# Experts' loops: gate transposes and normalised-row transposes moved from the head of a group into its middle

## The edit

In both loops the gates of group i + 1 are turned behind the third tile of group i instead of at the head of group i + 1, and ScalarE keeps them behind the far half of that tile. In the first loop the normalised rows of group i - 2 are turned behind the second tile of group i instead of ahead of its first, ScalarE keeps them behind the far half of the second tile instead of the first, and their products for the mixer follow the fourth tile instead of the third. No instruction is added or removed.

```diff
         @block.tensor
         def _(pe):
-            def late(i):
-                group_turn(nc, pe, follow, i, gw.xn[:, i % 2, :], TURN, k.ident, 1)
-
-            for i in range(GROUPS):
-                par = i % 2
+            def turn_gates(i):
                 if i:
                     pe.wait_ge(g_kept, i)
                 for c in range(4):
                     at = (i * 4 + c) * E
                     last = nc.tensor.transpose(GT[0:E, c * P:(c + 1) * P], b.gate8[:, at:at + E], k.ident[:, :])
                 last.then_inc(g_turned, 1)
-                if follow and i >= 2:
-                    late(i - 2)
+
+            def late(i):
+                group_turn(nc, pe, follow, i, gw.xn[:, i % 2, :], TURN, k.ident, 1)
+
+            for i in range(GROUPS):
+                par = i % 2
+                if i == 0:
+                    turn_gates(0)
                 for c in range(4):
...
-                    if c == 2 and follow and i >= 2:
+                    if c == 1 and follow and i >= 2:
+                        late(i - 2)
+                    if c == 2 and i + 1 < GROUPS:
+                        turn_gates(i + 1)
+                    if c == 3 and follow and i >= 2:
                         group_products(nc, pe, follow, i - 2, follow.W, k.XNT, EIGHT)
...
         @block.scalar
         def _(act):
-            for i in range(GROUPS):
-                par = i % 2
+            def keep_gates(i):
                 act.wait_ge(g_turned, i + 1)
                 if i >= 2:
                     act.wait_ge(bias_made, i - 1)
-                nc.scalar.activation(gt[par][:, :], GT[0:E, :], ACT.Copy).then_inc(g_kept, 1)
+                nc.scalar.activation(gt[i % 2][:, :], GT[0:E, :], ACT.Copy).then_inc(g_kept, 1)
+
+            for i in range(GROUPS):
+                if i == 0:
+                    keep_gates(0)
                 for c in range(4):
...
-                    if c == 0 and follow and i >= 2:
+                    if c == 1 and follow and i >= 2:
                         group_keep(nc, act, follow, i - 2, TURN, k.XNT)
+                    if c == 2 and i + 1 < GROUPS:
+                        keep_gates(i + 1)
```

## The computation

```python
x = x + attn_a(layernorm(x)); x = x + ffn(layernorm(x)); x = x + attn_b(layernorm(x)); x = x + ffn(layernorm(x))

def ffn(x, wg, W, b):                  # H = 128, E = 8 experts, T = 4096 tokens, C = T // E
    xt = x.reshape(T, H)
    probs = softmax(xt @ wg)
    idx = argmax(probs)
    mask = one_hot(idx, E)
    locations = cumsum(mask, axis=0) - mask
    mask = mask * (locations < C)
    gate = sum(probs * mask, axis=-1)
    # dispatch and combine are one-hot in token, expert and place, so a token's row is:
    # gate[t] * (xt[t] @ W[e].T + b[e]), for its expert e, or 0 where the expert is full
```

## Where the time went without the edit

| | |
|---|---|
| median of 3 runs | 2978.61 us (2976.66 to 2992.16) |
| profiled execution | 2989.87 us, span 2988.0 us, mean granted clock 0.917 |
| TensorE busy (PE) | 2555.0 us, 86% |
| VectorE busy (DVE) | 2633.9 us, 88% |
| ScalarE busy (ACT) | 2087.5 us, 70% |
| GpSimd busy (POOL) | 2273.3 us, 76% |
| first experts' loop | about 2357 to 2480 us of the span |
| second experts' loop | about 2907 to 2988 us of the span |

### One profiled run, no edit

The page is one execution under the profiler, slowest core; times in us unless marked ns, Lnnn a source line. Parts: engine busy times, 40 slices in busy tenths (PEclk is TensorE's granted clock), DMA queues, the critical chain, the costliest instruction groups (busy, mean ns, idle before and its releaser), DMA issues. The chain is left out here.

```text
span 2988.0 us, 55735 instructions
## 1 busy us (share of the span) xinstructions
PE 2555.0 (86%) x16480; PEld 1495.8 (50%) x16480; DVE 2633.9 (88%) x6567; ACT 2087.5 (70%) x6347; POOL 2273.3 (76%) x2876
## 2 busy tenths in 40 slices
PE   5888888888888888888988888888887786889868
PEld 3444444444444444444444444444444445777754
DVE  7999999999999999999999999999998354655537
ACT  4788888888888888888887888888887253222325
POOL 5899999989999999999999999999998242222205
PEclk7899999999999999999999999999999786655569
DMA  4444444444444444444444444444442000000000
GB/s 130 117 121 118 123 121 120 120 121 121 120 122 119 122 119 124 119 121 119 122 119 121 121 123 118 122 122 120 124 121 82 1 1 15 8 4 4 1 1 29
DMA packets 368965, 281.82 MB, mean 94 GB/s; under 512 B 27726, under 2 KB 366744, under 8 KB 368664
## 3 DMA queue, kind: packets, MB, share of 16 engines
q1 hardware_dynamic: 367736, 276.16, 33.1%
q10 hardware_dynamic: 928, 2.10, 0.2%
HBM read 139.48 MB, written 136.58 MB: 92 GB/s over the span
## 5 line engine op out<-in xcount | busy, mean ns | idle before, releaser
L969 DVE MAX8 top<-work 128x8 f32<-128x512 f32 x1536 | 995.3, 701 | 0.0
L978 DVE MATCH_REPLACE8 work<-top,work 128x512 f32<-128x512 f32 x1024 | 695.7, 698 | 0.0
L1055 POOL TENSOR_TENSOR scores<-scores,cut 128x512 f32<-128x512 f32 x512 | 642.0, 1276 | 0.0
L588 PE MATMUL bank<-probs_t,u 128*64 128x512 f32 x2048 | 473.3, 604 | 11.3 <-ACT u L824 1.4
L1047 POOL TENSOR_SCALAR cut<-scores,minus_max_and_least 128x512 f32<-128x512 f32 x512 | 354.2, 692 | 46.9
L876 ACT ACTIVATE probs_of_tile<-scores,minus_max_and_least 128x512 f32<-128x512 f32 x512 | 376.3, 767 | 13.1 <-POOL scores L1055 13.1
L1068 POOL TENSOR_SCALAR probs_of_tile<-probs_of_tile,inverse 128x512 f32<-128x512 f32 x512 | 349.4, 693 | 26.9 <-DVE inverse L935 1.4
L978 DVE MATCH_REPLACE8 work<-top,scores 128x512 f32<-128x512 f32 x512 | 347.8, 698 | 0.0
L966 DVE MAX8 top<-scores 128x8 f32<-128x512 f32 x512 | 330.8, 699 | 1.8 <-ACT scores L817 1.5
L1051 POOL TENSOR_SCALAR cut<-cut 128x512 f32<-128x512 f32 x512 | 305.7, 613 | 21.5
L795 ACT ACTIVATE band<-band 128x129 f32<-128x129 f32 x512 | 155.2, 304 | 224.5 <-DMA band<-probs_scratch 224.2
(11 more groups left out here) (269 smaller groups left out, 5089.4 us busy)
## 6 DMA issues: line engine op xcount, KB each, us to landing
probs_scratch<-probs_of_tile SPq DMA_DIRECT2D x256, 256.0 KB, 2.5
band<-probs_scratch SPq DMA_DIRECT2D x256, 256.0 KB, 3.2
rel_scratch<-rel SPq DMA_DIRECT2D x256, 254.0 KB, 3.1
relj<-rel_scratch SPq DMA_DIRECT2D x256, 128.0 KB, 2.3
relj<-rel_scratch SPq DMA_DIRECT2D x512, 64.0 KB, 2.5
stream<-in_L_attn_a_x SPq DMA_DIRECT2D x4, 512.0 KB, 8.3
mixer_xs<-stream_normed_t SPq DMA_DIRECT2D x8, 256.0 KB, 2.7
out_stream<-stream SPq DMA_DIRECT2D x8, 256.0 KB, 2.3
```

The source lines that it names most:

```text
L588: last = nc.tensor.matmul(U[HEADS[h], lo:hi], lhs, pt[mpar][:, h, jt, lo:hi], start=(jt == 0 and lo == 0), stop=(jt == NT - 1 and step > 0))
L969: nc.vector.max(top[q][:, h, 8 * rnd:8 * rnd + 8], work[:, h, :]).then_inc(s.next_tops, 1)
L978: nc.vector.match_replace(out=work[:, h, :], in_to_replace=top[q][:, h, 8 * rnd:8 * rnd + 8], in_values=sc[Tc][:, h, :] if rnd == 0 else w ...
L1055: nc.gpsimd.tensor_tensor(sc[Tc][:, h, :], sc[Tc][:, h, :], cut[:, h, :], ALU.add).then_inc(s.masked, 1)
```

## A guess before measuring

The prediction took TensorE to bound both experts' loops; in the first, 15.8 us of waits, six times 1.5 us of slow clock and a bit more for the longest-wait group made 26 us, giving 2952 us, range 2944 to 2963.

## Timing with the edit

The edit saved 1.2% of the run time.

| | before | with the change |
|---|---|---|
| median | 2977.64 us (4 runs) | 2944.41 us (4 runs, 2941.12 to 2954.46) |
| the same pair, timed again later | 2975.75 us (11 runs) | 2942.13 us (6 runs, 2939.19 to 2954.21) |
| span of the profiled execution | 2988.0 us | 2945.2 us |

The ratio is 0.9884 (95% interval 0.9844 to 0.9924), and 0.9888 (0.9867 to 0.9909) when timed again: faster by 33.2 and 33.6 us.

What follows compares the result with a forecast made beforehand.

Steps and rivals of the forecast that it cites:

- The second loop: Second experts' loop: nothing left to win, TensorE end to end at 8.59 us a group; gate transposes' 0.44 us only moves.
- The stage behind the first loop: Tail behind the first loop's last group: the last rows' chain is latency, so its time stays.
- the slow clock: First loop, first tile behind each wait: 3.24 us instead of 1.72; six times 1.5 us goes.
- the waits: First loop, ahead of a group's first tile: TensorE's 15.8 us of waiting for group_xn in six groups goes.
- a bit more: First loop, group with the longest wait: some gain beyond the 1.5 us of slow clock, no size of its own given.
- small slips: First loop, a group after the change: small losses raise TensorE's 9.8 us of work to 10.2 us.
- turned and kept one group ahead: First loop, gates after the change: transposed and copied one group early; transposes cost only their own 0.44 us.
- The strongest counter-case: First loop: later group_xn makes TensorE wait behind the second tile, clock stays low, 2980 us; no chance of its own given.
- there or nearly so: First loop, behind the second tile: rows turned some 4.5 us later, group_xn 2.6 to 4.2 us behind the gate transposes.

## Afterwards

### Why the prediction had the cause right and the gain too small

**Cause of the gain.** The kernel became 33 us faster (2977.6 to 2944.4 us, ratio 0.9884, interval 0.9844 to 0.9924). The main cause, worth 29.4 us, is that TensorE no longer waits in the first experts' loop and no longer runs slowly behind the waits: the loop took 107.7 and 107.8 us in two traces before, and 78.4 and 77.6 in two with the change. Ahead of a group's first tile TensorE waited for group_xn, the normalised rows that ScalarE makes, 15.8 us in six groups. Now it transposes them behind the second tile, when they are just ready in the third group and have been ready for 0.64 to 1.73 us in the five behind it, and the profile has it busy in all of the loop's 78.36 us.

**The second loop.** The prediction gave the second experts' loop no gain, since TensorE is its bound from end to end and the transposes only change place. It took 80.43 us before and 80.53 after. The stage behind the first loop, where the last rows are turned, was forecast to stay too, and took 20.57 and 20.74 us.

**Waits and clock.** The prediction named both: 15.8 us of waits, and the slow tile behind each. This was shown apart: with the wait filled by products that nothing uses, the waiting time stayed, the kernel took 2964.4 us (ratio 0.9944, 0.9916 to 0.9972) and the loop 11.5 us less than before. That part is clock. The other 17.9 us, by difference (29.4 less 11.5), is mainly TensorE's idle time at the head of the group. The Trainium skill, page "TensorE: Matmul & The Clock Gate", section "Part 1: The HAM clock gate", has the array fall to half of its clock (1.2 GHz) when it is idle and come back to 2.4 GHz when it is busy. The trace agrees, with a granted clock of 0.50 in products behind the longest wait and of 1.00 over the groups with the waits gone.

**Where the sum was too small.** The forecast was a gain of 26 us and a time of 2952 us. The step that failed is the size of its two terms, the slow clock and the waits: 10 and 15.8 us by the forecast, 11.5 and 17.9 in the runs. So the loop gained 29.4 us where the forecast had 26; the medians' further 4 us are taken up below.

- The slow clock was priced at six times 1.5 us and "a bit more" for the group with the longest wait, some 10 us to reach the sum of 26; it measured 11.5. In that group the slow stretch did not end with the first tile. The kernel before, windows of TensorE over the biases and the next two tiles there:

```profile
2384.75:2386.75 2.00, 2.00 (x9) 0.50 0.00 0
2386.75:2393.12 6.37, 6.37 (x9) 0.55 0.02 4
```

  They take 1.08 and about 3.5 us at full clock, so 3.8 us more were lost there, while another group lost nothing: its first tile took 1.88 us in the timeline, as at full clock. Six equal losses and a bit were the wrong form, though the errors in part cancel.
- The waits were taken from the profile's list of waits, 15.8 us. Between the gates' transposes (0.44 us a group, by the chain of waits) and the rows' TensorE did nothing for 4.36 us once and 2.47 to 2.48 five times, 16.7 us. The list gives less because it counts from the products' modelled ends (0.60 us for the same four transposes). The remaining 1.2 us to 17.9 were not taken apart.
- The forecast also put a group at 9.8 us of work, and at 10.2 with small slips; the groups took 9.92. The slips didn't come.

**What the forecast passed over.** It priced the gate transposes at their own 0.44 us and said of the gates only that they are turned and kept one group ahead; it gave no price to leaving them where they were. In the first loop their place matters: with the rows already moved, moving the gates too takes the loop from 97.3 to 78.4 us. With only the rows moved the loop took 97.3 us and the kernel 2970.0 (ratio 0.9976, 0.9955 to 0.9997): ScalarE has the copy of the gates, which the bias products need, behind group_xn in its program. TensorE waited for this copy ahead of the biases, 10.6 us in six groups, with one tile behind such a wait at a clock of 0.59. With only the gates moved the kernel took 2980.6 us (1.001, 0.9992 to 1.0027), and TensorE waited 18.4 us for group_xn. The parts alone shorten the loop by 10.5 and 2.7 us, both together by 29.4, and the 2.7 us are fewer slow products and not shorter waits. The forecast didn't work this out, and it is luck that its sum wasn't touched by it: the change moves both. The Trainium skill, page "PSUM — Partial Sum Buffer", section "Engine vs sequencer instructions", calls ScalarE's queue strictly first in, first out. The trace agrees: with only the rows moved the gates were turned by 2418.65 us, and their copy started at 2421.27, right behind group_xn's four instructions that began at 2419.72.

**The strongest counter-case.** It had group_xn come so much later behind shorter groups that TensorE would wait in the middle of the group. In the first group with rows it was at the edge: the transposes started 0.05 us behind group_xn's end, as they do behind a real wait, and some 0.1 us was lost (the tile ahead took 1.92 us instead of 1.82). The forecast, that group_xn would be there or nearly so, holds for this group too. Behind it the slack was 0.64 us, then 0.94 to 1.73 in the last four groups of about 9.92 us, so the shorter groups didn't use it up.

**What stays open.** The medians differ by 33.2 and 33.6 us, about 4 more than the loop. In the first pair of traces the only other stage that moves by more than 2 us is the mixer. It took 422.3 and 406.0 us in two traces before, 410.3 and 419.8 in two with the change, long at a clock of 0.61 and short at 0.65. Its code is the same in all kernels, and in three more, each with a part of the change or with the filler products, it took 405.3, 411.5 and 403.0 us. So the traces don't show that the change shortens it. With the mixer's time taken off, the two traces before are 28.5 to 33.1 us longer than the two with the change, 30.8 in the mean. The means of the runs differ by 34.6 us in the first timing (4 and 4 runs) and by 31.1 in the second (11 and 6), so part of the 4 us may be scatter; both intervals (0.9844 to 0.9924, 0.9867 to 0.9909) hold 29.4 us. Whether anything beyond the loop is the change's isn't shown.

### What to carry to other kernels

A transpose of something that another engine delivers belongs where TensorE has other work ahead of it, and the place is read from the producer's end in the trace: here 4.8 us of a tile, biases and a tile (2385.14 to 2389.94) cover it and leave 0.64 us in that group, but nothing in the group before it. So look at every group, and not at one. Look also at what stands behind the same producer in the other engine's program; moving one of two consumers only moves the wait to the other (15.8 us for group_xn became 10.6 for the gates). A short wait of TensorE can be charged twice, once as idle time and once in slow products behind it. The second part is measured by filling the wait with products nobody uses: here 11.5 of the loop's 29.4 us.

### What the runs showed of the hardware

- Waits of 1.5 us can be enough for slow products: with only the rows moved, the tile behind a wait of 1.52 us took 3.23 us at a granted clock of 0.59, where 1.72 is usual. Behind one of 1.53 us, 13 us later, the same tile took 2.69 us in the timeline, and two others of 1.53 us cost nothing (1.98 us in the timeline, at a clock of 1.00). In the kernel before, one first tile behind a wait of 2.32 us took 1.88, and with only the gates moved two behind waits of 2.75 and 2.76 us did, at no loss. The cost of a wait isn't the same each time.
- Two of GpSimd's instructions grew with the change. Over the six groups its stream addition took 1264 ns in the mean before, and group_rstd 1081 ns; with the change (groups by line, 2377 to 2434 us: busy, mean ns, idle before):

```profile
L1385 POOL TENSOR_TENSOR stream<-experts_one_sum,stream 128x512 f32<-128x512 f32 x6 | 9.6, 1594 | 0.5
L140 POOL TENSOR_TENSOR group_rstd<-group_vareps,group_mhalf 128x4 f32<-128x4 f32 x6 | 8.4, 1407 | 0.5
```

  It isn't TensorE's denser work alone: with the wait filled in the kernel before, both kept their lengths (1266 and 1080 ns). With only the rows moved group_rstd grew to 1408 ns and the addition did not (1265). What slows them wasn't tried. That it cost nothing here isn't shown either, since group_xn was only just in time in the third group.
- The same kernel's mixer took 422.3 us in one execution and 406.0 in another, at clocks of 0.61 and 0.65. The first pair of single traces differs by 42.8 us (2988.0 less 2945.2) where the medians differ by 33, so the stages must be compared one by one.
